# A two-layer vision tower on one core: the top-k of its last stage, 8 of each half plus 8 of a row of 128 sums

**Profiler page.** The page is one execution under the profiler, slowest core; times in us unless marked ns, Lnnn a source line. Parts: engine busy times, 40 slices in busy tenths (PEclk is TensorE's granted clock), DMA queues, the critical chain, the costliest instruction groups (busy, mean ns, idle before and its releaser), DMA issues.

```text
span 3489.4 us, 86768 instructions
## 1 busy us (share of the span) xinstructions
PE 2178.5 (62%) x25233; PEld 1682.8 (48%) x25233; DVE 2571.6 (74%) x17978; ACT 1599.1 (46%) x4542; POOL 1715.8 (49%) x4040
## 2 busy tenths in 40 slices
PE   8996776588766455553455555565655655555654
PEld 3443655478656344443344444454544444444543
DVE  0003999656211189887799999999999999999997
ACT  0001222122111144343477766677666776666774
POOL 0001444232488655555355555555555555555554
PEclk9998888697787765655566666655555566666555
DMA  7772222321133201011000000000000000000000
GB/s 319 289 289 76 68 69 67 75 63 48 51 76 68 46 28 32 27 32 37 5 7 7 8 8 7 7 7 8 8 8 7 7 7 8 8 7 7 7 9 7
DMA packets 164121, 166.69 MB, mean 48 GB/s; under 512 B 42981, under 2 KB 148759, under 8 KB 159961
## 3 DMA queue, kind: packets, MB, share of 16 engines
q1 hardware_dynamic: 146745, 147.99, 12.8%
q0 software_dynamic: 17312, 17.92, 2.6%
HBM read 130.64 MB, written 35.18 MB: 48 GB/s over the span
## 4 chain that ended last, share of the span: by engine, by line
DVE 45%; issue 6%; PE 1%; ACT 0%; POOL 0%; DVEq 0%; DMA 0%; SPq 0%; POOLq 0%; ACTq 0%
DVE pr_si L1733 6%; DVE pr_sw L1723 6%; DVE pr_si L1719 6%; DVE pr_oh_lo L1782 5%; DVE pr_sv L1728 4%; DVE pr_sv L1715 4%; DVE pr_cw L1746 3%; DVE pr_cw L1757 2%; DVE pr_w_hi L1786 2%; DVE pr_cm L1750 2%; DVE pr_cm L1742 2%; DVE pr_oh_hi L1780 1%; DVE pr_w L1784 1%; DVE pr_wE L1793 1%; DVE pr_xn L1701 0%
## 5 line engine op out<-in xcount | busy, mean ns | idle before, releaser
L1495 PE MATMUL pr_ps<-pr_w_hi,pr_oh_lo 128*32 128x8 f16 x16640 | 269.0, 205 | 341.1 <-DVE pr_o L1799 323.3
L1495 PEld LDWEIGHTS pr_ps<-pr_w_hi,pr_oh_lo 128*32 128x32 f16 x16640 | 264.4, 158 | 352.9 <-DVE pr_w_hi L1786 340.2
L1617 ACT ACTIVATE pr_apart<-pr_lo,pr_minus 128x256 f16<-128x256 uint16 x780 | 317.2, 495 | 0.0
L1454 PE MATMUL pr_ps<-pr_ident,pr_q 128*128 128x128 f32 x260 | 72.2, 433 | 357.1 <-ACT pr_q L1567 357.1
L143 PE MATMUL em_ps<-em_x,em_w 128*128 128x512 f32 x576 | 253.7, 599 | 8.9 <-DMA em_x<-in_x_main 8.9
L1462 PE MATMUL pr_ps<-pr_kblk,pr_qT 128*128 128x256 f32 x520 | 219.9, 595 | 29.6 <-ACT pr_qT L1573 29.6
L1454 PEld LDWEIGHTS pr_ps<-pr_ident,pr_q 128*128 128x128 f32 x260 | 46.5, 217 | 379.7 <-issue 349.3
L174 DVE SCALAR_TENSOR_TENSOR em_tokT<-em_ps,em_bias,em_pos 128x512 f32<-128x512 f32 x16 | 12.0, 751 | 261.5 <-PE em_ps L132 251.9
L1719 DVE FIND_INDEX8 pr_si<-pr_sv,pr_s 128x8 uint32<-128x64 f32 x1040 | 203.5, 219 | 0.0
L1733 DVE FIND_INDEX8 pr_si<-pr_sv,pr_sw 128x8 uint32<-128x64 f32 x1040 | 203.4, 218 | 0.0
L1723 DVE MATCH_REPLACE8 pr_sw<-pr_sv,pr_s 128x64 f32<-128x64 f32 x1040 | 202.8, 209 | 0.0
(11 more groups left out here) (321 smaller groups left out, 7424.1 us busy)
## 6 DMA issues: line engine op xcount, KB each, us to landing
em_x<-in_x_main SPq DMA_DIRECT2D x16, 2560.0 KB, 13.6
em_x<-in_x_main SPq DMA_DIRECT2D x16, 1536.0 KB, 7.0
mx_w_e<-in_w_ffn SPq DMA_DIRECT2D x16, 578.0 KB, 4.0
a_x<-h SPq DMA_DIRECT2D x64, 130.0 KB
a_xr<-h SPq DMA_DIRECT2D x64, 130.0 KB
h<-a_h SPq DMA_DIRECT2D x64, 130.0 KB
em_x<-in_x_main SPq DMA_DIRECT2D x16, 512.0 KB, 3.8
h<-em_tok POOLq DMA_DIRECT2D x16, 260.0 KB, 10.0
```

Of the source, the lines that this page charges most:

```text
L1495: last = nc.tensor.matmul(ps_w[g * 32:(g + 1) * 32, u * HI * SPLIT:(u + 1) * HI * SPLIT], oh_lo[:, :, c], w_hi[:, :, :, c].rearrange("p a ...
L1617: last = nc.scalar.activation(apart[:, e - e0, :], lo[:, :], ACT.Abs, bias=minus[:, e:e + 1])
```

**Timings so far.**

| What | Value |
| --- | --- |
| Time, median of 3 runs (lowest to highest) | 3485.78 us (3485.76 to 3488.45) |
| Profiled execution, its span | 3491.06 us, 3489.4 us |
| VectorE busy from 2000 to 3000 us | 940.39 of 1000 us |
| ScalarE, GpSimd, TensorE matmuls busy there | 692.58, 578.72, 584.73 us |
| Granted TensorE clock there | 0.61 of full speed |
| One turn of the loop (the BATCH_NORM_STATS2 at 2503.34 us to that at 2530.71) | 27.37 us |
| GpSimd's four products for `gblk`, in that turn | 2.23 us |
| TensorE, in that turn: `output`, 256 scatter matmuls, `inner` | 1.14, 4.12, 2.08 us |
| VectorE waiting for `ident` at the start of `peer` | 12.33 us, once |

**Task.**

```python
def _L1_ffn_ref(hidden_states, Wq, bq, ln_g, ln_b, keys0, keys1, expert_down, expert_up):
    H, QD, K, PK = (8, 64, 16, 64)
    q = (hidden_states @ Wq.T + bq).reshape(b, s, H, QD)
    ...
    s0 = jnp.einsum('bshq,eq->bshe', _l2norm(q0), _l2norm(keys0))
    s1 = jnp.einsum('bshq,eq->bshe', _l2norm(q1), _l2norm(keys1))
    sc0, ix0 = jax.lax.top_k(s0, K)
    sc1, ix1 = jax.lax.top_k(s1, K)
    cs = (sc0[..., :, None] + sc1[..., None, :]).reshape(b, s, H, K * K)
    ci = (ix0[..., :, None] + ix1[..., None, :]).reshape(b, s, H, K * K)
    fs, pos = jax.lax.top_k(cs, K)
    fi = jnp.take_along_axis(ci, pos, axis=-1)
    w = jax.nn.softmax(fs, axis=-1)
    down = expert_down[fi]
    up = expert_up[fi]
    inner = jnp.einsum('bsd,bshkd->bshk', hidden_states, down)
    act = jax.nn.gelu(inner, approximate=False)
    out = jnp.einsum('bshk,bshko->bso', act * w, up)
    return out
```

**Change tried.** After `match_replace` has taken the 8 best of a half out of its 64 scores, ScalarE adds to the rest the best score of the other half (`extend`, 16 instructions a tile); the two halves of a head stand in one row of 128, and VectorE takes the 8 best of that row (`beyond`). They go into places 8 to 15 of the candidates, in place of the sums with ranks 9 to 16. The candidates fall from 51 to 43. `BY_ACT` gives VectorE 24 of 32 one-hot rows in place of 20. The order changes in every engine's `body`. The constants of three later stages are loaded during `embed`, into tiles that stay.

```diff
+    C, SLOTS = 43, 32
-    BY_ACT = (20, 32)
+    BY_ACT = (24, 32)
...
 GpSimd, sums and numbers
+                    after(pool, S["ext_built"], t)
...
+                    pool.wait_ge(S["ei_ready"], t + 1)
+                    nc.gpsimd.tensor_tensor(gate_e[:, :], one[:, :], one[:, :], ALU.add)
+                    st.link(nc.gpsimd.tensor_copy(eif[:, :, :], ei[:, :, :]))
+                    st.mark(nc.gpsimd.tensor_tensor(eif[:, :, :], eif[:, :, :], wide(halves[:, :, 1, 0:1]), ALU.add))
+                    st.link(nc.gpsimd.tensor_tensor(eh[:, :, :], eh[:, :, :], wide(base[:, :].unsqueeze(2)), ALU.mult))
+                    nc.gpsimd.tensor_tensor(candi[:, :, 8:16], eif[:, :, :], eh[:, :, :], ALU.add).then_inc(S["candi_ready"], 1)
...
 GpSimd, body
-                    if has(i, -2):
-                        blocks(i - 2, k)
+                    if has(i, 0):
+                        sums(i)
                     if has(i, 2):
                         root_x(i + 2)
-                    if has(i, 0):
-                        sums(i)
                     if has(i, 0):
                         numbers(i)
+                    if has(i, -2):
+                        blocks(i - 2, k)
...
 TensorE, body
-                    if has(i, -2):
-                        output(i - 2)
                     if has(i, -1):
                         scatter(i - 1)
+                    if has(i, -2):
+                        output(i - 2)
...
 ScalarE
+                def extend(t):
+                    a.wait_ge(S["s_taken"], t + 1)
+                    a.wait_ge(S["svs_ready"], t + 1)
+                    after(a, S["ei_ready"], t)
+                    for r in range(R):
+                        h, u = r // 2, r % 2
+                        last = nc.scalar.activation(ext[:, h, u * PK:(u + 1) * PK], sw[:, r, :], ACT.Identity,
+                                                    bias=svs[:, 2 * h + 1 - u, 0:1], scale=nrm[:, r:r + 1])
+                    last.then_inc(S["ext_built"], 1)
...
 ScalarE, powers
                     a.wait_ge(S["cand_ready"], t + 1)
+                    a.wait_ge(S["ext_max"], t + 1)
...
 ScalarE, body (apart_from is the first half of one_hots: 8 Abs rows)
                         move_i(i - 1)
+                        apart_from(i - 1)
                     if has(i, 1):
                         scale_q(i + 1)
+                    if has(i, 0):
+                        extend(i)
+                    if has(i, 1):
                         move_q(i + 1)
                     if has(i, -1):
                         move_w(i - 1)
...
 VectorE, best
+                    if has(t, 2):
+                        norm_x(t + 2)
...
                     if has(t, -1):
+                        total(t - 1)
                         parts(t - 1)
...
-                        last = nc.vector.max(sv[:, r, 8:16], sw[:, r, :])
...
-                        last = nc.vector.max_index(si[:, r, 8:16], sv[:, r, 8:16], sw[:, r, :])
...
+                def beyond(t):
+                    st = Steps(v, S["t_step"], PT * t + 3)
+                    v.wait_ge(S["ext_built"], t + 1)
+                    after(v, S["cand_exp"], t)
+                    gate(st, 4)
+                    for h in range(H):
+                        last = nc.vector.max(cand[:, h, 8:16], ext[:, h, :])
+                    last.then_inc(S["ext_max"], 1)
+                    v.wait_ge(S["ext_max"], t + 1)
+                    after(v, S["candi_ready"], t)
+                    gate(st, 5)
+                    for h in range(H):
+                        last = nc.vector.max_index(ei[:, h, :], cand[:, h, 8:16], ext[:, h, :])
+                    last.then_inc(S["ext_step"], 1)
+                    v.wait_ge(S["ext_step"], t + 1)
+                    nc.vector.tensor_scalar(eh[:, :, :], ei[:, :, :], float(PK), None, ALU.is_ge).then_inc(S["ei_ready"], 1)
...
 VectorE, body
+                    if has(i, 0):
+                        best(i)
...
                     if has(i, -2):
                         add_up(i - 2)
                     if has(i, -1):
+                        hots(i - 1)
                     if has(i, 0):
+                        beyond(i)
+                        rank(i)
                     if has(i, -2):
                         finish(i - 2)
...
 build
+        held = {name: ctx.enter_context(nc.sbuf_tensor("of_" + name, list(d[name].shape), F32)) for _, names in LATER for name in names}
```

More of the change, by code:

```diff
@@ L74, in paired, with embed @@
             body(2 * g + k, k)
-def embed(nc, d, dst):
+LATER = (("a0_in", ("ident", "w_kq", "b_kq", "wvT", "wp", "bv_cols", "bp_rows", "gate_w", "cos", "sin", "tri")),
+         ("a1_in", ("wq1", "wk1", "wo1", "b_qk1", "rows1", "bound", "thirds")),
+         ("pr_in", ("wq_peer", "brow_peer", "gb_peer", "blk_ones", "down_cols", "up_rows", "keys_pad")))
+def embed(nc, d, dst, held):
     NB = 8
@@ L161, in body @@
                     last.then_inc(s["tok_ready"], 1)
-                paired(a, body, BLOCKS)
+                body(0, 0)
+                for ready, names in LATER:
+                    for name in names:
+                        a.dma_start(held[name][:], d[name]).then_inc(held[ready], 16)
+                body(1, 1)
+                with a.Fori(1, BLOCKS // 2) as g:
+                    for k in range(2):
+                        body(2 * g + k, k)
             @block.vector
@@ L199, in row_stats, with attend0 @@
     last.then_inc(done, 1)
-def attend0(nc, d, src, dst, table, probs, xfT):
+def attend0(nc, d, src, dst, table, probs, xfT, held):
     E = 16
@@ L209, in sb @@
             return ctx.enter_context(nc.sbuf_tensor("a0_" + name, shape, dt))
-        wkq = sb("wkq", [D, 4, D])
-        bkq = sb("bkq", [D, 4])
-        wvT = sb("wvT", [D, D]); wp = sb("wp", [D, D]); bv = sb("bv", [D, T]); bp = sb("bp", [T, D])
+        wkq, bkq, wvT, wp, bv, bp = (held[n] for n in ("w_kq", "b_kq", "wvT", "wp", "bv_cols", "bp_rows"))
         wvp = sb("wvp", [D, D]); bvp = sb("bvp", [T, D])
-        gate_w = sb("gate_w", [D, E])
-        cos = sb("cos", [D, T]); sin = sb("sin", [D, T]); tri = sb("tri", [T, T])
-        ident = sb("ident", [P, P])
+        gate_w, cos, sin, tri, ident = (held[n] for n in ("gate_w", "cos", "sin", "tri", "ident"))
         x = sb("x", [T, GB, D]); xr = sb("xr", [T, GB, D]); xn = sb("xn", [T, GB, D])
@@ L284, in _ @@
                 pool.wait_ge(s["ready"], 1)
-                pool.wait_ge(s["consts_in"], 176)
+                pool.wait_ge(held["a0_in"], 176)
                 def body(i):
@@ L303, in _ @@
             def _(pe):
-                pe.wait_ge(s["consts_in"], 176)
+                pe.wait_ge(held["a0_in"], 176)
                 nc.tensor.matmul(ps[:, 0, 0:D], wvT[:, :], wp[:, :], start=True, stop=True)
@@ L390, in _ @@
             def _(v):
-                v.wait_ge(s["consts_in"], 176)
+                v.wait_ge(held["a0_in"], 176)
                 nc.vector.tensor_scalar(wkq[:, 0:2, :], wkq[:, 0:2, :], D ** -0.5, None, ALU.mult)
@@ L463, in _, with attend1 @@
                 pipelined(v, body, STEPS, 3, 1)
-def attend1(nc, d, src, dst):
+def attend1(nc, d, src, dst, held):
     with ExitStack() as ctx:
@@ L471, in sb @@
             return ctx.enter_context(nc.sbuf_tensor("a1_" + name, shape, dt))
[L472 to L475, removed]
+        wq, wk, wo, bqk, rows1, bound, thirds, ident = (held[n] for n in ("wq1", "wk1", "wo1", "b_qk1", "rows1", "bound", "thirds", "ident"))
         x = sb("x", [T, GB, D]); xr = sb("xr", [T, GB, D]); xn = sb("xn", [T, GB, D]); xb = sb("xb", [T, GB, D]); xb2 = sb("xb2", [T, GB, D])
@@ L497, in _ @@
             def _(sp):
-                for to, name in ((wq, "wq1"), (wk, "wk1"), (wo, "wo1"), (bqk, "b_qk1"), (rows1, "rows1"), (bound, "bound"),
-                                 (thirds, "thirds"), (ident, "ident")):
-                    sp.dma_start(to[:], d[name]).then_inc(s["consts_in"], 16)
                 def body(i):
@@ L520, in _ @@
                 pool.wait_ge(s["ready"], 1)
-                pool.wait_ge(s["consts_in"], 128)
+                pool.wait_ge(held["a1_in"], 112)
                 def body(i):
@@ L546, in _ @@
             def _(pe):
-                pe.wait_ge(s["consts_in"], 128)
+                pe.wait_ge(held["a1_in"], 112)
                 pe.wait_ge(s["scaled"], 1)
@@ L588, in _ @@
                 nc.scalar.preload_act_table_set("natural_log_exp_and_others")
-                a.wait_ge(s["consts_in"], 128)
+                a.wait_ge(held["a1_in"], 112)
                 a.wait_ge(s["scaled"], 1)
@@ L627, in _ @@
             def _(v):
-                v.wait_ge(s["consts_in"], 128)
+                v.wait_ge(held["a1_in"], 112)
                 nc.vector.tensor_scalar(wq[:, :], wq[:, :], D ** -0.5, None, ALU.mult)
@@ L1186, with peer @@
 TILES = N // P
-def peer(nc, d, src, dst):
+def peer(nc, d, src, dst, held):
     H, QD, HALF, PK, K = 8, 64, 32, 64, 16
-    C, SLOTS = 51, 32
-    HOLE = 41
```

(129 more changed lines are left out.)

13 lines of the change are left out of this document (4 added, 9 removed).

**Forecast.** A loop through ScalarE and VectorE bounds the turn: 17.2 us to w plus 11.4 make 28.6, the tail about 1 more. 2.2 us over 65 turns add 145 us, constants return some 10: 3620 us, between 3460 and 3690.

**Outcome.** The edit cost 8.3% of the run time.

The changed kernel takes 3774.89 us (3774.36 to 3775.64, 4 runs) beside 3487.11 us for the kernel before on the same chip: ratio 1.0825, 95% interval 1.0806 to 1.0843, so 288 us slower.

A forecast was written before the change was run, and what follows sets the result against it.

The forecast's parts named there:

- The loop: ScalarE's row puts the copy of w some 17.2 us after xn; VectorE, ready at about 14.7, waits 2.5 us.
- the size of extend: Last stage, ScalarE: 16 extend instructions at the 0.2 us of scale_q's, 3.3 us, ahead of the copy of w.
- The tail: After beyond: GpSimd's numbers (1.3 us), gblk products (2.2), gelu, output and inner (2.08); adds about 1 us a turn.
- the way to lo: Start of ScalarE's row: from the normalised x to the copy of the indices 7.0 us, then the Abs rows.
- VectorE's own account: VectorE's work in the last stage: 5.3 us removed, 1.2 us wait hidden, 4.2 us added; turn about 25.2 us.
- the best case named: Extend at 0.1 us spacing, tail hidden, VectorE's 25.2 to 25.5 us set the turn: about 3350 us; chance of faster 0.17.
- The constants: Constants loaded earlier give back some 10 us of the run.

**Why the direction was right and the size too small.**

**The main cause.** The change put ScalarE's 16 instructions that build the row of 128 sums, 5.3 us a turn, and eight rows of Abs (3.2 us) ahead of ScalarE's copy of the weights. VectorE needs that copy for its products, and after them come the new 8 best of 128, the ranking, the normalised x, and then in its own program order the first round of 8 of the next turn and the low indices, which ScalarE's Abs rows read. So the two engines form one loop without slack: VectorE waits 3.8 us a turn for the copy, where it had none of this wait before, and ScalarE waits 1.0 us a turn for the low indices. With 15 of the 16 instructions left out (their row holds a constant), and nothing else changed, the time fell from 3774.89 to 3516.57 us in one run: 258 of the 288 us lost.

**The loop was foreseen.** The prediction was right that the time would rise, and by this mechanism. It said that the copy of w would come after VectorE had finished its one-hot rows, and that VectorE would wait 2.5 us a turn. That held, at 3.7 us in the turn read from the timeline and 3.8 in the mean. It also held that VectorE's load is not what counts: giving four one-hot rows back from VectorE to ScalarE raised the time to 3889.53 us.

**The step that failed: the size of extend.** Extend is the 16 ScalarE instructions that build the row of 128 sums. The prediction gave them the 0.2 us spacing of the instructions that scale the queries, 3.3 us in all. They follow each other at 0.33 us and take 5.3 us. The difference of 2.0 us a turn over some 64 turns is about 130 us, the most of the 155 us between the 3620 us forecast and the time. The instructions taken as the model have one per-partition pointer (scale) and read PSUM; extend has two (scale and bias) and reads SBUF. With the second pointer taken away, the spacing was 0.24 us and the time 3672.82 us. Where the last 0.04 us beside 0.20 come from, SBUF in place of PSUM or something else, no run here shows.

The Trainium skill, on the page "ScalarE: Activation LUTs", section "What ACT_TABLE_LOAD costs", says that an ACTIVATE costs 186 ns plus 0.833 ns an element, about 93 ns more for each [128,1] pointer operand, and that consecutive ones overlap by about 93 ns; estimated from that, 64 elements with two pointers are spaced 332 ns and with one pointer 239 ns. The trace agrees for extend: 331 ns and 239 ns. It does not for the instructions that scale the queries: estimated in the same way these are 239 ns apart too, and the trace has 196. With 332 ns the forecast turn would have been 2.0 us longer.

**The tail was foreseen, at two thirds of its size.** The prediction added about 1 us for GpSimd's products, the output matmuls and what follows them, now behind the search for places. VectorE's wait for the output matmuls measured 1.56 us a turn. With the products moved ahead of that search alone, the wait was gone and the time was 3663.71 us.

**A smaller miss: the way to lo.** The prediction went from the normalised x to the low indices (lo) by way of ScalarE's copy of the indices, and its sum left 7.2 us up to the first Abs. In the changed kernel it is 7.6. That copy was not what set it: VectorE waited for it 2.2 us in 31 turns. VectorE comes to lo in its own order, behind the first round of 8 and the sum of the weights, which the change put ahead of lo.

**VectorE's own account was right for the new work and wrong for the old.** The new 8 best of 128 took 4.0 us (4.2 was forecast). But the turn did not lose the 1.0 us of VectorE's own work that was forecast (26.2 to 25.2 us), only 0.4, and of the wait of 1.2 us for x that the change was to hide, 0.6 stayed. The four rows of the high index took 1.05 us in place of 0.62, and the 24 others 3.66 us where the spacing before gives 3.25; GpSimd's sums now run beside the first of them, where it stood idle before; in one turn the low-index rows beside the sums took 255 to 290 ns each, and those behind them 214 to 225. So the best case named, VectorE alone at 25.2 to 25.5 us a turn and about 3350 us, was too low: with both waits taken away by leaving out 15 extend instructions and moving GpSimd's products away from the rows and the end of the turn, the turn took 26.95 us and the run 3431.35 us. The 0.6 us wait for x was still in it, and the normalised x took 0.80 us in place of 0.35.

**The constants.** Loading those of three later stages early gave back more than the 10 us forecast: the last stage began 18.7 us earlier.

**What stays open.** The runs with extend left out show what it costs, not that the same row could be had for nothing. No kernel put extend at another place in ScalarE's order.

**What to carry to other kernels.**

Work moved off the busiest engine is free only if its new place has slack up to the next thing that engine waits for: write down the whole loop of both engines in program order, one turn round, before counting the work saved. Price a new instruction by a row with the same operands, not only the same shape; here one pointer more was 0.09 us, 1.5 us a turn and 102 us of the run. And ask what will run beside the instructions that stay, for their durations are not constants.

**What the runs showed of the hardware that was not expected.**

VectorE's one-hot rows (TENSOR_SCALAR, 128x256, uint16 to fp16) follow each other at 0.135 us while GpSimd is idle (2.71 us for 20 in the kernel before). Beside GpSimd's products, 24 of them took 4.96 us, 0.21 each; with the same products moved elsewhere, 3.66 us. From 2000 to 3000 us the mean of one (the second figure behind the bar, in ns) was, with the products beside the rows and with them moved away, in this order:

```profile
L1827 DVE TENSOR_SCALAR pr_oh_lo<-pr_lo 128x256 f16<-128x256 uint16 x864 | 178.6, 283 | 0.0
```
```profile
L1834 DVE TENSOR_SCALAR pr_oh_lo<-pr_lo 128x256 f16<-128x256 uint16 x888 | 135.4, 228 | 0.0
```

The whole difference lies in a few rows. With the products beside them, four of every 24 rows took 532 to 547 ns and none of the others over 292. There was one long row for each of the four products; it began some 0.06 to 0.12 us behind its product and ended 0.08 to 0.09 us behind it:

```profile
2508.32 0.54 POOL L1409 TENSOR_TENSOR pr_gblk<-pr_act,pr_wE 32x128 f32<-32x128 f32 x1
2508.40 0.54 DVE L1827 TENSOR_SCALAR pr_oh_lo<-pr_lo 128x256 f16<-128x256 uint16 x1
```

With the products moved away, no row in that stretch took over 293 ns. The slowdown cancelled almost all that taking the wait at the end of the turn away should have brought: 3494.95 us beside 3516.57, and 3431.35 once the two were apart. MATCH_REPLACE8 and MAX8 ran beside the same products at the end of the turn, in the changed kernel, without a like effect: the first round's MATCH_REPLACE8 of the ranking took 191 ns in the mean and the second round's MAX8 190, and 189 each with the products beside the rows.

The Trainium skill, on the page "SBUF — State Buffer", section "Who interferes with whom", says that VectorE and GpSimd share one pair of SBUF ports, and that a `tensor_scalar`, which can run in a two-port mode, then contends with GpSimd: the one that issues first has the pair for its whole instruction, and the other waits. The trace agrees: a row that begins 0.08 us behind a product of 0.54 us ends only when the product has ended. Order alone does not explain all: beside GpSimd's first sum of indices (128x256, 0.74 us) the normalised x took 0.75 us where it began 0.06 us behind the sum, and 0.84 us where it began 0.02 us ahead of it. Which mode the rows ran in, no run here shows.
